# Choosing the last two routing batches inside the causal stage, with slot tables of their own, and counting the loaded experts in two steps

## The diff under test

Batch 8 is now chosen, counted and given slots at the end of the causal stage, where batch 7 is; before, that was the start of the expert stage. Batches 7 and 8 get slot tables of their own (`slot_own`) instead of the one that all batches up to 7 shared, so `expert_weights` of batch 7 has no wait for earlier scatters. The rows of tiles 22 to 26 are loaded up to an iteration earlier on SyncE's queue, and the last three halves of experts 2 and 3 are issued ahead of the last store of h2. In the expert stage, SyncE counts experts 0 to 3 as loaded before it issues the loads of experts 4 to 7. The order of work on each engine at the end of the causal stage is adapted.

```diff
@@ -543,7 +543,7 @@
          "choice": sb("choice", [P, 4]), "onehot": sb("onehot", [P, 4, 2, NE]), "rest": sb("rest", [P, 4, NE]),
          "gap": sb("gap", [P, 4]), "exp_gap": sb("exp_gap", [P, 4]), "denom": sb("denom", [P, 4]), "w": sb("w", [P, 4, 2]),
          "chosen": sb("chosen", [P, 5, NE], BF16), "slot_e": sb("slot_e", [P, 4, NE]), "pick": sb("pick", [P, 4, 2, NE]),
-         "slot_f": sb("slot_f", [P, 4, 2]), "slot_u": sb("slot_u", [P, 4, 2], U32), "slot_last": sb("slot_last", [P, 4, 2], U32), "w_e": sb("w_e", [P, 4, 2, NE]),
+         "slot_f": sb("slot_f", [P, 4, 2]), "slot_u": sb("slot_u", [P, 4, 2], U32), "slot_own": sb("slot_own", [P, 2, 4, 2], U32), "w_e": sb("w_e", [P, 4, 2, NE]),
          "xrows": sb("xrows", [P, 9, XROW])}
     for n in ("prepared", "logits_taken", "picked", "gap_done", "chosen_done", "exp_gap_done", "ranked", "slot_steps", "ranks_taken", "w0_done", "weight_steps",
               "weighed", "xn2_stored", "pads_in"):
@@ -588,7 +588,8 @@
 
 
 def slots_of(r, c):
-    return r["slot_last"] if isinstance(c, int) and c == 8 else r["slot_u"]
+
+    return r["slot_own"][:, c - 7] if isinstance(c, int) and c > 6 else r["slot_u"]
 
 
 def over_experts(t, c):
@@ -870,15 +871,17 @@
                 for k in range(4):
                     iteration(4 * u + k, True)
                     load_rows(sp, r, xn_dram, 4 * u + (k - 9), k, 32 * u - 96 if k == 0 else 32 * u - 64)
-            for t in range(28, NTILE + 1):
+            for t in range(28, NTILE):
                 iteration(t, t < NTILE - 2)
-                known_rows(t - 9)
-            for t in range(24, 27):
-                known_rows(t)
-            store_h2(NTILE - 1)
+                for tile in {28: (19,), 29: (20,), 30: (21, 22), 31: (23, 24)}[t]:
+                    known_rows(tile)
+            known_rows(25)
+            known_rows(26)
+            iteration(NTILE, False)
             sp.wait_ge(kv_full, NTILE)
             for e, half in ((2, 1), (3, 0), (3, 1)):
                 load_half(sp, halves, halves_dram, halves_in, e, half)
+            store_h2(NTILE - 1)
             sp.wait_ge(h2_stored, 16 * NTILE)
             sp.wait_ge(xn2_stored, 16 * DIRECT)
             sp.wait_ge(tables_in, 16 * len(tables))
@@ -963,13 +966,15 @@
                 known_scatter(i - 10)
             known_scatter(22)
             expert_weights(pool, r, small["tok"], 6, [(j, 32 * (5 if j == 0 else 6)) for j in range(4)])
-            iteration(NTILE, False, True, True, False)
-            for t in range(23, 26):
+            spread_recip(NTILE - 1)
+            known_scatter(23)
+            rstd(NTILE - 2, var2, rstd2, var2_done, rstd2_done)
+            for t in range(24, 27):
                 known_scatter(t)
-            iteration(NTILE + 1, False, False, True, False)
-            known_scatter(26)
-            expert_weights(pool, r, small["tok"], 7, [(j, 32 * 7) for j in range(1, 4)])
-            scatter_rows(pool, r, xs_dram, 7, 1, None)
+            rstd(NTILE - 1, var2, rstd2, var2_done, rstd2_done)
+            expert_weights(pool, r, small["tok"], 7, ())
+            for j in range(1, 4):
+                scatter_rows(pool, r, xs_dram, 7, j, None)
 
         @block.scalar
         def _(act):
@@ -1063,9 +1068,10 @@
             iteration(NTILE - 1, True, True, True, False)
             exp_of_gap(nc, act, r, 6)
             iteration(NTILE, False, True, True, False)
+            exp_of_gap(nc, act, r, 7)
             iteration(NTILE + 1, False, False, True, False)
-            exp_of_gap(nc, act, r, 7)
             iteration(NTILE + 2, False, False, True, False)
+            exp_of_gap(nc, act, r, 8)
 
         @block.vector
         def _(dve):
@@ -1157,7 +1163,7 @@
 
             def iteration(i, new, mid, late, routed, next_norm, ranked=None, weighed=None, first=None, second=None):
                 if ranked is not None:
-                    take_ranks(nc, dve, r, bank[0 if known(i) and i > NTILE else 6][:, PAIR:], ranked)
+                    take_ranks(nc, dve, r, bank[6][:, PAIR:], ranked)
                 if new:
                     take_q(i)
                 if next_norm:
@@ -1232,9 +1238,19 @@
             iteration(30, True, True, True, True, True, first=6)
             iteration(31, True, True, True, True, False, second=6)
             iteration(32, False, True, True, True, False, ranked=6, weighed=6)
-            iteration(33, False, False, True, True, False)
             choose(nc, dve, r, logits, m8, 7)
-            iteration(34, False, False, False, True, False, ranked=7, weighed=7)
+            residual_sum(NTILE - 1)
+            stats_of_h2(NTILE - 1)
+            take_parts(NTILE - 2)
+            take_ranks(nc, dve, r, bank[0][:, PAIR:], 7)
+            norm_h2(NTILE - 1)
+            pick_slots(nc, dve, r, 7)
+            first_weights(nc, dve, r, 7)
+            take_parts(NTILE - 1)
+            choose(nc, dve, r, logits, m8, 8)
+            take_ranks(nc, dve, r, bank[1][:, PAIR:], 8)
+            pick_slots(nc, dve, r, 8)
+            first_weights(nc, dve, r, 8)
 
         @block.tensor
         def _(pe):
@@ -1421,10 +1437,14 @@
             iteration(NTILE - 1, True, True, True, True, False)
             count(32, 6)
             iteration(NTILE, False, True, True, True, False)
-            iteration(NTILE + 1, False, False, True, True, False)
+            transpose_xn2(NTILE - 2)
+            project_out(NTILE - 1)
             pe.wait_ge(pT_taken, 4 * NTILE)
             rank(nc, pe, r, bank[0][:, PAIR:], 7)
+            route(NTILE - 2, False)
+            add_parts(NTILE - 2, False)
             iteration(NTILE + 2, False, False, False, True, False)
+            rank(nc, pe, r, bank[1][:, PAIR:], 8)
 
 
 def routed_experts(nc, logits, r, halves_dram, halves, halves_in, w3, small, xn_dram, xs_dram, pads, out_dram):
@@ -1489,16 +1509,18 @@
             sp.sem_inc(sp_held, 1)
             for b in range(4):
                 sp.dma_start(xg[b], xs_dram[bass.ds(at[b], P), :]).then_inc(xg_in[b], 16)
+            for e in range(4):
+                sp.wait_ge(halves_in[e], 2 * 16)
+                sp.sem_inc(experts_loaded, 1)
             for e in range(4, NE):
                 for half in range(2):
                     load_half(sp, halves, halves_dram, halves_in, e, half)
-            for e in range(NE):
+            for e in range(4, NE):
                 sp.wait_ge(halves_in[e], 2 * 16)
                 sp.sem_inc(experts_loaded, 1)
 
         @block.scalar
         def _(act):
-            exp_of_gap(nc, act, r, 8)
             write_pads(act, range(3, NE))
 
             def load_block(b, slot):
@@ -1543,8 +1565,6 @@
 
         @block.gpsimd
         def _(pool):
-            for j in range(2, 4):
-                scatter_rows(pool, r, xs_dram, 7, j, None)
             expert_weights(pool, r, tok, 8, ())
             for j in range(2, 4):
                 scatter_rows(pool, r, xs_dram, 8, j, None)
@@ -1592,11 +1612,6 @@
                 instruction.then_inc(r["picked"], 1)
                 dve.wait_ge(r["picked"], steps[0])
 
-            choose(nc, dve, r, logits, expert_m8, 8)
-            take_ranks(nc, dve, r, bank[1], 8)
-            pick_slots(nc, dve, r, 8)
-            first_weights(nc, dve, r, 8)
-
             dve.wait_ge(r["ranks_taken"], 9)
             V.tensor_copy(pads_at[:], r["base"][0:1, :]).then_inc(pads_known, 1)
             step(V.tensor_tensor(count[:], r["base"][:], slot_base[:], ALU.subtract))
@@ -1659,7 +1674,6 @@
 
         @block.tensor
         def _(pe):
-            rank(nc, pe, r, bank[1], 8)
             pe.wait_ge(experts_known, 1)
 
             def transpose_x(b, slot):
```

## The program it belongs to

```python
h = dilated_attention(x)                 # every second token, segments of 128, 16 heads
h = h + causal_attention(layernorm(h))   # window of 128, 16 heads, 4 key/value heads
xn = layernorm(h)                        # 4096 tokens
logits = xn @ router_w.T                 # 8 experts
vals, idx = top_k(logits, 2); w = softmax(vals)
h = h + sum_k w[k] * (silu(xn @ w1[idx[k]]) * (xn @ w2[idx[k]])) @ w3[idx[k]]
```

## Baseline

| | |
|---|---|
| median of 3 runs | 1403.17 us (1401.87 to 4531.51) |
| the profiled execution's own time | 1404.38 us |
| its span | 1402.8 us |
| busy: TensorE (PE) | 1309.1 us, 93% |
| busy: VectorE (DVE) | 814.0 us, 58% |
| busy: ScalarE (ACT) | 777.9 us, 55% |
| busy: GpSimd (POOL) | 560.5 us, 40% |
| TensorE busy in 960 to 970, 970 to 980, 980 to 990 us | 7.43, 5.55, 2.49 us |
| TensorE busy in 990 to 1000, 1000 to 1010, 1010 to 1020, 1020 to 1030 us | 0.22, 0.00, 1.09, 3.46 us |

### Profiler output for the unedited kernel

The page is one execution under the profiler, slowest core; times in us unless marked ns, Lnnn a source line. Parts: engine busy times, 40 slices in busy tenths (PEclk is TensorE's granted clock), DMA queues, the critical chain, the costliest instruction groups (busy, mean ns, idle before and its releaser), DMA issues. The chain is left out here.

```text
span 1402.8 us, 33124 instructions
## 1 busy us (share of the span) xinstructions
PE 1309.1 (93%) x10531; PEld 1038.2 (74%) x10532; DVE 814.0 (58%) x1708; ACT 777.9 (55%) x3019; POOL 560.5 (40%) x678
## 2 busy tenths in 40 slices
PE   6999999999999779999999999996069999999997
PEld 5998889988899657777777777774056667766665
DVE  5645555455554657888888888884324433344433
ACT  6767676666766547777777777784012222222221
POOL 2555645444454123233444444444313333333333
PEclk9999999999999989999999999998579999999999
DMA  7144323332233245433433343335775665566655
GB/s 276 52 146 135 132 100 125 114 112 90 97 126 106 75 157 167 142 128 113 136 116 134 120 143 120 132 111 172 275 255 103 101 104 101 104 106 99 104 100 81
DMA packets 82636, 179.22 MB, mean 128 GB/s; under 512 B 11184, under 2 KB 12720, under 8 KB 81968
## 3 DMA queue, kind: packets, MB, share of 16 engines
q1 hardware_dynamic: 49760, 98.60, 20.9%
q0 software_dynamic: 23024, 60.86, 19.2%
q10 hardware_dynamic: 9808, 19.21, 5.1%
HBM read 93.93 MB, written 89.49 MB: 131 GB/s over the span
## 5 line engine op out<-in xcount | busy, mean ns | idle before, releaser
L1570 POOL DMA_INDIRECT out<-d_y,d_idx_out x71 | 110.7, 1560 | 261.7 <-DMA out<-d_y,d_idx_out 174.3
L1005 ACT ACTIVATE b_probs<-b_bank,b_neg_max 128x128 f32<-128x128 f32 x512 | 182.2, 402 | 30.9 <-DVE b_neg_max L1122 30.9
L1685 PE MATMUL d_bank<-halves,d_xg_T_hi 128*128 x568 | 184.6, 406 | 13.9 <-SPq L1497 13.3
L255 ACT ACTIVATE a_probs<-a_bank,a_neg_max 128x64 f32<-128x64 f32 x512 | 153.1, 411 | 76.9 <-DVE a_neg_max L351 76.9
L429 PE MATMUL a_bank<-a_x_hi,wqkv_hi 128*128 128x256 f32 x512 | 146.1, 285 | 12.9 <-DVE wqkv_lo L303 10.4
L429 PE MATMUL a_bank<-a_x_lo,wqkv_hi 128*128 128x256 f32 x512 | 145.9, 285 | 0.0
L429 PE MATMUL a_bank<-a_x_hi,wqkv_lo 128*128 128x256 f32 x512 | 145.7, 285 | 0.0
L1626 DVE TENSOR_TENSOR d_hidden<-d_gate,d_bank 128x256 f32<-128x256 f32 x71 | 29.9, 421 | 198.0 <-ACT d_gate L1518 198.0
L895 POOL TENSOR_TENSOR b_rstd<-b_var,b_minus_half 128x1 f32<-128x1 f32 x64 | 35.9, 562 | 258.7 <-DVE b_var L1081 217.1
L255 ACT ACTIVATION_READ_ACCUMULATOR a_probs<-a_bank,a_neg_max 128x1 f32 x512 | 139.1, 304 | 0.0
L248 ACT ACTIVATE a_k_blk<-a_bank,a_bqk_sb 32x256 f32<-32x256 f32 x256 | 119.5, 467 | 33.3 <-PE a_bank L429 30.1
(11 more groups left out here) (211 smaller groups left out, 3450.1 us busy)
## 6 DMA issues: line engine op xcount, KB each, us to landing
r_xrows<-xs_dram ACTq DMA_DIRECT2D x67, 260.5 KB, 2.8
halves<-halves_dram SPq DMA_DIRECT2D x16, 1024.0 KB, 8.7
a_x_raw<-x_pairs SPq DMA_DIRECT2D x16, 512.0 KB, 4.0
weights_arena<-w POOLq DMA_DIRECT2D x32, 256.0 KB, 3.3
h_dram<-h_out SPq DMA_DIRECT2D x32, 256.0 KB, 2.0
h1b_dram<-h1b_out SPq DMA_DIRECT2D x32, 256.0 KB, 4.1
halves_dram<-chunk_hi POOLq DMA_DIRECT2D x32, 256.0 KB, 2.3
halves_dram<-chunk_lo POOLq DMA_DIRECT2D x32, 256.0 KB, 2.9
```

The source lines that it names most:

```text
L255: last = nc.scalar.activation(probs[a][:, h, :], bank[2 * a + i][:, (h % 8) * SEG:(h % 8 + 1) * SEG], ACT.Exp, bias=neg_max[a][:, h:h + 1] ...
L1005: last = nc.scalar.activation(probs[:, g, j, :], bank[g][:, j * P:(j + 1) * P], ACT.Exp, bias=neg_max[:, h:h + 1], accum_out=sums[:, h:h + 1])
L1570: pool.indirect_dma_start(out_dram, bass.IndirectOffsetOnAxis(idx_out[slot][:, 0:1], 0), y[par][:], None, compute_op=ALU.add).then_inc(add ...
L1685: last = nc.tensor.matmul(bank[2 + par][:], x[:, kt], w, start=n == 0, stop=n == 3 * KT - 1)
```

## Measured

The edit saved 1.1% of the run time.

| | before | after |
|---|---|---|
| median of four runs each | 1404.11 us | 1387.94 us (1387.3 to 1389.03) |
| ratio after to before, 95% interval | | 0.9892, 0.9881 to 0.9904 |
| the profiled execution's own time | 1404.38 us | 1387.3 us |
| its span | 1402.8 us | 1385.8 us |

The change takes 16.2 us off the median (1404.11 - 1387.94).

What follows compares the result with a forecast made beforehand. The prediction took a row of waits, not TensorE, to bound the seam between causal stage and experts. Its terms, 11.8 + 7 - 2 = 17 us saved, gave 1386 us, with 1380 to 1394 as the range.

Steps and rivals of the forecast that it cites:

- The count of experts: First up-projection: counting experts 0 to 3 ahead of SyncE's issues of 4 to 7 saves 11.8 us, all on the path.
- The way to the gathers: Block 0's rows, from the last tile's norm to the gathers: slots cast 7.6 us earlier, about 7 us reaching the gathers.
- the own slot table: Batch 7's slots: with an own table the cast needs only the picked slots, without the 6.84 us idle for older scatters.
- the rows read earlier: End of the causal stage: rows loaded earlier clear GpSimd in time but add nothing of their own.
- the step from the rstd to the cast: Last tile: norm, slots and weights estimated at 2 us after the rstd's end at 978.50, giving 980.5.
- The loads beside the first blocks: Expert stage: 8 MB of experts 4 to 7 flow while the first blocks gather and add, costing 2 us.
- a slower landing goes straight to the end: Expert stage: an addition takes 4.7 us to land, nearly a block's pace of 5.15 us, so slower landing delays the end.
- The 8 us on each of the first four additions: Strongest way to slower: 8 us longer per addition under the loads, 32 us lost against 19 gained, giving 1416 us.

## Review

### Why the prediction was right, and where it was not

**The main cause.** Two waits in series at the seam between the causal stage and the experts were cut, and both lay on the path to the end. The larger was SyncE's: it counted experts 0 to 3 as loaded only after it had been held for some 15 us issuing the loads of the other four, though the first four were long there. With the early count as the only change the kernel took 1393.04 us instead of 1403.82, 10.8 us less. The other was the way from the last tile to the first gather: with the rest of the change alone it took 1397.50 us, 6.3 us less, from which the slower blocks described below are already taken off. Both together took 1386.55 us on the same chip, 17.3 us less, against 10.8 + 6.3 = 17.1: within the spread of the runs they add, as waits in series do.

**The count of experts, put at 11.8 us: right.** The price was read as the time by which the first up-projection started after the low halves of block 0, on which it depends, were done. The time from the first gather to the first up-projection fell from 17.39 to 5.84 us, 11.6 us, and now the up-projection starts 0.26 us after the low halves.

**The way to the gathers, put at 7 us: right in size, wrong in its parts.** From the last store of h2 to the first gather it fell from 32.65 to 25.39 us, 7.3 us. The prediction gave it to the own slot table, by the 6.84 us that the shared one had waited for older scatters, and said that the rows read earlier add nothing of their own. That step failed. In the changed kernel the last of the older scatters begins at 971.79 us, ahead of the last rstd (976.40, GpSimd's step of the last tile's norm), and before only at 980.28, after it (977.93). With batch 7 put back into the shared table, its wait included, its slots are cast 1.9 us later and the gathers go some 1.6 us later, not 7. The wait was long because the older scatters started late and then landed slowly, 7.8 us from the start of the last to the cast; most of what the table would have saved had gone once they started early, through rows read earlier and GpSimd's new order together. Whether the table alone, with rows and order as before, would have brought most of the 7.3 us wasn't tried. The size came out partly by luck: counted from the last store the cast came 8.6 us earlier, since the step from the rstd to the cast, put at 2 us, took 1.00; but the ten scatters behind it took 16.50 us from the cast to the start of the last one instead of 14.94.

**The loads beside the first blocks, put at 2 us: they cost about 1.** The loads of experts 4 to 7 fill the DMA engines until about 1030 us. The first addition into the output took 7.7 us to land instead of 4.6 to 4.9, and the second started 8.65 us after it (1029.29 - 1020.64) instead of 5.80. The prediction held that a slower landing goes straight to the end. It did not: by the second addition the loads are nearly done, so one addition is hit, TensorE works on ahead, and the fifth and sixth additions follow the one before them by 2.60 and 3.92 us instead of 3.72 and 5.13. From the first up-projection to the sixth addition it took 1.0 us longer in one pair of traces (40.82 against 39.81 us) and 0.7 us in the other (41.08 against 40.34). The Trainium skill (DMA: Bandwidth & Descriptors, section Queues, rings and completion order) states that each DMA engine takes turns between the queues that have work for it, packet by packet; the trace agrees in that between 1024 and 1028 us both queues moved data, 0.26 MB of the addition and 0.99 MB of the loads, so the addition is slowed and not held until their end. The 8 us on each of the first four additions, named as the way to a slower kernel, did not come.

**What the sum lacked: 2.3 us.** In the blocks after the sixth addition, where the change alters no instruction, a block takes 5.1768 us instead of 5.1400. 65 blocks of 0.037 us make 2.4 us, and the trace has 2.3. The larger slot table moved the tiles allocated after it by 32 bytes. The kernel before, with nothing changed but 32 unused bytes more in its old slot table, has the same pace of 5.1768 us and takes 1406.86 us instead of 1404.67, ratio 1.0019 (1.0010 to 1.0029). The prediction took a slot table to be free.

From the last store on, the landmarks give 7.3 + 11.6 - 1.0 - 2.3 = 15.6 us, where the prediction had 7 + 11.8 - 2 = 17. The medians differ by 16.2 us in one set of runs and by 17.3 in the other. That the time came so near to the forecast owes something to two errors of opposite sign: 1 us too much for the loads, and 2.3 us that were not seen.

### What to carry to other kernels

Where an engine both issues transfers and signals that earlier ones have landed, signal first: here eight issues of 1 MB held SyncE for some 15 us, and whoever waited for its signal waited for them too. When a wait for a resource is to be priced, ask why the resource comes late; if the same change makes it come early, removing the wait and bringing the resource forward can't both be counted. Compare the pace of loops that a change doesn't touch too: a table that grows by 32 bytes moves the tiles behind it, and a loop bound by TensorE can show it.

### What was not expected of the hardware

Moving tiles by 32 bytes changed the time of the up-projection's matmuls alone: 403 to 405 ns and 393 to 397 ns in the profile's modelled durations, some 0.04 us over the twelve of a block (2.75 to 2.77 us became 2.80 to 2.81), with the granted clock at 1.00 in both. Of its operands in SBUF the weights lie at a fixed place and only the rows (d_xg_T_hi, d_xg_T_lo) moved, so the place of these is the likely cause. The rows are what is loaded into TensorE here and the weights are streamed, yet the loads themselves kept their 189 and 188 ns; and the rows of the down-projection and the transposes moved too without a change in their 593 and 272 ns. Which address is good, and why, stays open. The Trainium skill (SBUF — State Buffer, section Operand start alignment) has an operand start at any multiple of its element's size, and says that this is about legality, not speed; the runs here show that two legal places can differ in speed, by 0.7% of a block.

The pace of the expert stage is otherwise steady to a degree that makes such effects measurable in single traces: 5.1400 us in all three traces with the old layout (two of the kernel before, one with the early count), and 5.1768 or 5.1769 us in all five with the tiles moved.
